# Linear attention on one core: contexts in bursts of two steps, and a tile's five jobs in two places

## The edit

The contexts of two steps are computed in one burst, behind the scores of the first and third steps, for which `aw` has a third buffer (steps 1 and 3 share one). The five jobs are put in front of the features of two steps: the query and key projections in step 0, and the value projection, the output projection and the transposes in step 2. The query projection writes the bank of the contexts, and the output projection a bank of diagonal scores. ScalarE's and VectorE's orders follow.

```diff
@@ -195,7 +195,8 @@
         qk_part = [sb("qk_high", [P, 2, T], F32R), sb("qk_low", [P, 2, T], F32R)]
 
         qk_stack = sb("qk_stack", [P, 2, GROUPS, T], F32R)
-        aw = [sb(f"aw{i}", [P, NSEQ, 2, 2, AW]) for i in range(2)]
+        aw_odd = sb("aw_odd", [P, NSEQ, 2, 2, AW])
+        aw = [sb("aw_zero", [P, NSEQ, 2, 2, AW]), aw_odd, sb("aw_two", [P, NSEQ, 2, 2, AW]), aw_odd]
         ctxT = [sb(f"ctxT{i}", [P, T]) for i in range(2)]
         ctxv = sb("ctxv", [P, T])
         den = sb("den", [P, T])
@@ -222,7 +223,8 @@
         DIAG_BANK = [[bk[2], bk[3]], [bk[0], bk[1]]]
         CROSS_BANK = [bk[4], bk[5]]
         Q_BANK, KEY_BANK = [bk[0], bk[4]], [bk[1], bk[5]]
-        JOB_BANK = bk[2]
+        JOB_BANK, WOUT_BANK = bk[2], bk[3]
+        AW_FREED = (-1, 0, 0, 1)
         PY_BANK, PTOK_BANK = bk[3], bk[6]
         C_BANK = bk[6]
 
@@ -543,9 +545,9 @@
 
                 for e in range(2):
                     act.wait_ge(cross_psum, 2 * (GROUPS * i + g) + e + 1)
-                    if e == 0 and not (first and g < 2):
-                        act.wait_ge(aw_used, GROUPS * i + g - 1)
-                    nc.scalar.copy(aw[g % 2][:, :, e, :, P:S],
+                    if e == 0 and not first or e == 0 and g == 3:
+                        act.wait_ge(aw_used, SETS * i + AW_FREED[g])
+                    nc.scalar.copy(aw[g][:, :, e, :, P:S],
                                    CROSS_BANK[e][:, :].rearrange("p (b y t) -> p b y t", b=NSEQ, y=2)).then_inc(cross_ready, 1)
 
             def qk_high(i, a, src=X_BANK):
@@ -557,7 +559,7 @@
                                      bias=bqk_sb[:, a:a + 1]).then_inc(qk_high_ready, 1)
 
             def ctx_copy(i, o, first=False):
-                act.wait_ge(aw_used, GROUPS * i + 2 * (o + 1))
+                act.wait_ge(aw_used, SETS * i + o + 1)
                 if not first:
                     act.wait_ge(placed, 16 * PLACES * i)
                 if not first and o == 1:
@@ -571,18 +573,20 @@
 
             def attn_body(i, after, first=False, second=False, before_last=False, last=False):
                 for g in range(GROUPS):
+                    if g == 0 and not last:
+                        qk_high(i + 1, 0, C_BANK)
                     if g < 3:
                         features(i, g + 1, first)
                     elif not last:
                         features(i + 1, 0, False)
+                    if g == 0 and not last:
+                        qk_high(i + 1, 1)
                     if first and g == 1:
                         normalise(NT + 2, 2)
                     if g == 2 and not last:
                         rows_copied(i + NT + 2, xnTh if before_last else anTh)
                     if g == 3 and not (before_last or last):
                         normalise(i + NT + 3, after)
-                    if g < 2 and not last:
-                        qk_high(i + 1, g)
                     cross_copied(i, g, first)
                     if g == 0 and not first:
                         ctx_copy(i - 1, 1, second)
@@ -1111,9 +1115,9 @@
                 for b in range(NSEQ):
                     for e in range(2):
                         dve.wait_ge(diag_psum, 4 * (GROUPS * i + g) + 2 * b + e + 1)
-                        if b == 0 and e == 0 and not (first and g < 2):
-                            dve.wait_ge(aw_used, GROUPS * i + g - 1)
-                        blocks = aw[g % 2][:, b, e, :, :].rearrange("p y (k t) -> p y k t", t=P)[:, :, 0:3:2, :]
+                        if b == 0 and e == 0 and (g == 3 or not first):
+                            dve.wait_ge(aw_used, SETS * i + AW_FREED[g])
+                        blocks = aw[g][:, b, e, :, :].rearrange("p y (k t) -> p y k t", t=P)[:, :, 0:3:2, :]
                         V.tensor_tensor(blocks, DIAG_BANK[b][e][:, :].rearrange("p (y k t) -> p y k t", y=2, k=2),
                                         causal[:, :].unsqueeze(1).unsqueeze(1).to_broadcast([P, 2, 2, P]),
                                         ALU.mult).then_inc(diag_ready, 1)
@@ -1169,17 +1173,19 @@
             def attn_body(i, par, after, first=False, second=False, before_last=False, last=False):
 
                 for g in range(GROUPS):
-                    if g == 1 and not last:
+                    if g == 0 and not last:
+                        qk_low(i + 1, 0, C_BANK)
+                    if g == 2 and not last:
                         values(i + 1, 1 - par)
+                    if g == 2 and not (first or second):
+                        attn_finished(i - 2, i - 2, WOUT_BANK)
                     if g < 3:
                         key_features(i, g + 1, first)
                     elif not last:
                         key_features(i + 1, 0, False)
                     diag_masked(i, g, first)
-                    if g < 2 and not last:
-                        qk_low(i + 1, g)
-                    if g == 3 and not (first or second):
-                        attn_finished(i - 2, i - 2)
+                    if g == 0 and not last:
+                        qk_low(i + 1, 1)
                     if g == 2 and not (before_last or last):
                         dve.wait_ge(shift_ready, i + 1)
                         stats(i + NT + 3, after)
@@ -1435,7 +1441,7 @@
                     pe.wait_ge(diag_ready, 4 * GROUPS * NT)
                 ffn_hidden(t, 0, odd)
                 if first:
-                    context(NT - 1, GROUPS - 1, 1, False)
+                    contexts(NT - 1, 1, 1)
                 else:
                     ffn_output(u - 1, 5)
                 ffn_hidden(t, 1, odd)
@@ -1470,10 +1476,10 @@
                     for k in range(5, K2):
                         ffn_output(u, k)
 
-            def projected(i):
+            def projected(i, dst=X_BANK):
                 pe.wait_ge(ctxn_ready, i + 1)
                 for r in range(SUB):
-                    last = mm(X_BANK[:, r * P:(r + 1) * P], ctxnT[:, r * P:(r + 1) * P], wout_p[:, :],
+                    last = mm(dst[:, r * P:(r + 1) * P], ctxnT[:, r * P:(r + 1) * P], wout_p[:, :],
                               start=True, stop=True)
                 last.then_inc(attn_psum, 1)
 
@@ -1525,62 +1531,56 @@
                             if b == 1 and y == 1:
                                 last.then_inc(cross_psum, 1)
 
-            def context(i, g, par, first):
-
-                o, y = divmod(g, 2)
-                if g == 0:
+            def contexts(i, o, par):
+
+                if o == 0:
                     pe.wait_ge(v_ready, i + 1)
-                if y == 0 and not (first and g == 0):
-                    pe.wait_ge(ctxT_ready, SETS * i + o)
-                pe.wait_ge(diag_ready, 4 * (GROUPS * i + g + 1))
-                pe.wait_ge(cross_ready, 2 * (GROUPS * i + g + 1))
-                for b in range(NSEQ):
-                    for half in range(2):
-                        for j in range(HG):
-                            scored = aw[g % 2][:, b, j % 2, j // 2, :]
-                            at = y * 2 * HG * VW + (o * HG + j) * VW
-                            keys = v_aug[par][:, 2 * b + half, at:at + VW]
-                            rows = slice(j * VW, (j + 1) * VW)
-                            if half == 0:
-                                mm(C_BANK[rows, b * S:(b + 1) * S], keys, scored[:, 0:S], start=(y == 0 and b == 0),
-                                   stop=False, tile_position=(0, j * VW), skip_group_check=True)
-                            else:
-                                last = mm(C_BANK[rows, b * S + P:(b + 1) * S], keys, scored[:, S:AW], start=False,
-                                          stop=True, tile_position=(0, j * VW), skip_group_check=True)
+                pe.wait_ge(ctxT_ready, SETS * i + o)
+                pe.wait_ge(diag_ready, 4 * (GROUPS * i + 2 * o + 2))
+                pe.wait_ge(cross_ready, 2 * (GROUPS * i + 2 * o + 2))
+                for y in range(2):
+                    for b in range(NSEQ):
+                        for half in range(2):
+                            for j in range(HG):
+                                scored = aw[2 * o + y][:, b, j % 2, j // 2, :]
+                                at = y * 2 * HG * VW + (o * HG + j) * VW
+                                keys = v_aug[par][:, 2 * b + half, at:at + VW]
+                                rows = slice(j * VW, (j + 1) * VW)
+                                if half == 0:
+                                    mm(C_BANK[rows, b * S:(b + 1) * S], keys, scored[:, 0:S], start=(y == 0 and b == 0),
+                                       stop=False, tile_position=(0, j * VW), skip_group_check=True)
+                                else:
+                                    last = mm(C_BANK[rows, b * S + P:(b + 1) * S], keys, scored[:, S:AW], start=False,
+                                              stop=True, tile_position=(0, j * VW), skip_group_check=True)
                 last.then_inc(aw_used, 1)
 
-            def jobs_before(i, g, last):
-
```

(56 more changed lines are left out.)

## What the kernel has to compute

```
x = x + 0.5 * ffn(layernorm(x))
qkv = layernorm(x) @ Wqkv.T + bqkv            # 16 heads of 8 channels
for each chunk of 128 tokens (two per sequence):
    qp, kp = relu(q @ proj), relu(k @ proj)   # 64 features a head
    aw  = (qp @ kp.T) * lower_triangle
    out = (qp @ kv_state + aw @ v) / (qp . k_state + sum(aw) + 1e-6)
x = x + out @ Wout.T + bout
x = x + 0.5 * ffn(layernorm(x))
```

## The kernel as it stood

| | |
|---|---|
| time, median of three runs | 912.49 us (911.39 to 914.82) |
| profiled execution | 913.23 us, its span 911.5 us |
| PE busy | 875.0 us, 96% |
| DVE busy | 696.8 us, 76% |
| ACT busy | 569.9 us, 63% |
| POOL busy | 444.4 us, 49% |
| stretch 450 to 500 us (attention) | PE 49.72, DVE 39.98, ACT 31.46 us busy, granted clock 1.00, DMA share 0.41 |

### Its profile

The page is one execution under the profiler, slowest core; times in us unless marked ns, Lnnn a source line. Parts: engine busy times, 40 slices in busy tenths (PEclk is TensorE's granted clock), DMA queues, the critical chain, the costliest instruction groups (busy, mean ns, idle before and its releaser), DMA issues.

```text
span 911.5 us, 25681 instructions
## 1 busy us (share of the span) xinstructions
PE 875.0 (96%) x8466; PEld 628.1 (69%) x8466; DVE 696.8 (76%) x1998; ACT 569.9 (63%) x1071; POOL 444.4 (49%) x504
## 2 busy tenths in 40 slices
PE   1999999999998999999999999999999999999997
PEld 1565566566665777777777777877786777777775
DVE  6888888866667778778777878887778777777774
ACT  1465666555454766666666666666546787787775
POOL 8345343799951121322112222222017888888884
PEclk9999999999999999999999999999999999999999
DMA  8200000000003344343333444444410000000000
GB/s 202 47 0 12 0 0 0 1 0 0 0 0 93 95 117 115 99 108 98 99 99 101 115 115 98 109 115 115 107 35 24 24 23 12 23 23 12 23 23 24
DMA packets 46789, 52.56 MB, mean 58 GB/s; under 512 B 8032, under 2 KB 25952, under 8 KB 46752
## 3 DMA queue, kind: packets, MB, share of 16 engines
q1 hardware_dynamic: 44736, 51.60, 21.7%
q10 hardware_dynamic: 2016, 0.47, 0.3%
HBM read 5.58 MB, written 4.19 MB: 11 GB/s over the span
## 4 chain that ended last, share of the span: by engine, by line
PE 85%; DVE 6%; ACT 4%; issue 2%; POOL 2%; DMA 1%; SPq 1%; POOLq 0%; DVEq 0%; ACTq 0%
PE bank L1512 13%; PE bank L1294 7%; PE bank L1545 6%; PE bank L1296 6%; PE bank L1295 6%; PE bank L1327 6%; PE bank L1523 6%; PE bank L1368 6%; PE bank L1493 4%; PE bank L1428 3%; PE bank L1548 3%; PE bank L1289 3%; PE bank L1424 2%; PE bank L1426 2%; PE bank L1425 2%
## 5 line engine op out<-in xcount | busy, mean ns | idle before, releaser
L1117 DVE TENSOR_TENSOR aw<-bank,causal 128x512 f32<-128x512 f32 x256 | 159.1, 684 | 48.5 <-PE bank L1512 47.5
L1512 PEld LDWEIGHTS bank<-qf,kf 64*128 64x128 f32 x2048 | 123.6, 189 | 19.6 <-issue 6.7
L1512 PE MATMUL bank<-qf,kf 64*128 64x128 f32 x2048 | 135.8, 279 | 1.3 <-DVE kf L1167 1.0
L548 ACT COPY aw<-bank 128x512 f32<-128x512 f32 x128 | 68.8, 590 | 76.2 <-PE bank L1523 76.2
L722 POOL TENSOR_TENSOR anTl<-xnT,anTh 128x512 fp32r<-128x512 f32 x14 | 18.0, 1287 | 192.2 <-ACT anTh L570 192.2
L531 ACT ACTIVATE qf<-bank 128x512 f32<-128x512 f32 x128 | 69.4, 595 | 51.7 <-PE bank L1493 51.6
L703 POOL TENSOR_TENSOR ez<-two,z 128x32 f32<-128x32 f32 x16 | 94.0, 5874 | 8.1 <-DVE z L1080 8.1
L811 POOL TENSOR_TENSOR ez_all<-two,z_all 128x32 f32 x16 | 86.7, 5449 | 1.0 <-DVE z_all L1007 1.0
L1545 PE MATMUL bank<-aw,v_aug 128*32 128x256 f32 x1024 | 80.2, 385 | 0.0
L1327 PE MATMUL bank<-qf,w_clean 128*128 128x512 f32 x128 | 69.7, 629 | 0.0
L1523 PE MATMUL bank<-qf,kf 64*128 64x128 f32 x1024 | 68.1, 272 | 0.0
(11 more groups left out here) (227 smaller groups left out, 2223.2 us busy)
## 6 DMA issues: line engine op xcount, KB each, us to landing
qk_stack<-qk_high SPq DMA_DIRECT2D x128, 128.0 KB, 2.7
qk_stack<-qk_low SPq DMA_DIRECT2D x128, 128.0 KB, 2.7
den<-ctxT SPq DMA_DIRECT2D x32, 128.0 KB, 2.1
ctxv<-ctxT SPq DMA_DIRECT2D x32, 128.0 KB, 2.0
out_x<-x_all SPq DMA_DIRECT2D x16, 256.0 KB, 2.3
x_all<-in_L_attn_x SPq DMA_DIRECT2D x7, 512.0 KB, 7.1
w_clean<-in_L_ffn_W SPq DMA_DIRECT2D x2, 256.0 KB, 3.9
x_all<-in_L_attn_x SPq DMA_DIRECT2D x2, 256.0 KB, 5.9
```

Of the source, the lines that this page charges most:

```text
L548: nc.scalar.copy(aw[g % 2][:, :, e, :, P:S], CROSS_BANK[e][:, :].rearrange("p (b y t) -> p b y t", b=NSEQ, y=2)).then_inc(cross_ready, 1)
L1117: V.tensor_tensor(blocks, DIAG_BANK[b][e][:, :].rearrange("p (y k t) -> p y k t", y=2, k=2), causal[:, :].unsqueeze(1).unsqueeze(1).to_bro ...
L1512: last = mm(DIAG_BANK[b][e][:, at:at + P], k[rows, cols], q[rows, cols], start=True, stop=True)
```

## On the chip

About level: a run takes 0.44% more time than it did.

The changed kernel takes 916.22 us (median of 5 runs, 915.08 to 917.44) against 911.59 us of the kernel before on the same chip (median of 5): ratio 1.0044, interval 1.0023 to 1.0065. The change makes the kernel slower, by about 4.6 us in the medians, where 907 us were forecast.

What follows compares the result with a forecast made beforehand. TensorE was taken to set the attention stage's pace at 24.7 us a tile. About 0.95 us gained less 0.6 us lost nets 0.35 us a tile, some 5 us over 14 full tiles: 907 us, range 899 to 916.

Steps and rivals of the forecast that it cites:

- Step 1: TensorE in an attention tile: fewer array-shape passes and the transposes' shorter wait gain together about 0.95 us a tile.
- eight fewer passes between array shapes: TensorE in each tile: 8 passes between full jobs, 64-row products and 32-column contexts instead of 16, removing 0.8 us.
- the transposes' wait: TensorE in each tile: moving the transposes away from the contexts, where they wait behind VectorE's low part, gives 0.16 us.
- Step 2: Scores' second half in each tile: waiting for VectorE's rectified keys, with no job between, costs about 0.6 us.
- the one named: Scores' second half waiting for VectorE's rectified keys: 2.23 us against 2.06 us, so 0.17 us in two more steps.
- The net: Each attention tile: about 0.95 us gained less about 0.6 us lost leaves 0.35 us.
- Step 3: Whole kernel: the net gives some 5 us over 14 full tiles; loading, both feed-forward stages and transfers keep their time.
- The other side that was named: Two short steps: VectorE's lag and ScalarE's copies cost every step another 0.25 us, about 921 us; slower by over 0.5%: 0.17.

## Looking back

### Why the prediction was wrong

**The main cause.** The change puts the high part of the next tile's queries ahead of the rectified features on ScalarE. That part must wait for the stacking transfers of the tile that is running, the DMA transfers that read its buffer. In a steady tile these have landed; in the first tile they land at about 295 us, nearly 4 us after the features are there, and TensorE waited 4.76 us inside its first scores and then ran the rest of the step at a lower clock. With the old order put back in the first tile alone the changed kernel took 909.87 us instead of 916.22; with the new order in the first tile alone the kernel before took 916.42 us instead of 912.31.

**Step 1, what TensorE gains in a tile: right.** The forecast was 0.95 us a tile from eight fewer passes between array shapes and from the transposes' wait. From start to start in the timelines, the five jobs of a tile hold TensorE 4.55 us before and 4.01 us after, the contexts 5.92 and 5.47 us: 0.99 us. For instance the second projection's first product now follows 0.23 us behind the one before it (514.65 to 514.88 us), without the 0.1 us of a change of shape. The Trainium skill, "TensorEngine Tiling (Array Packing)", section "Key Properties", says that a change of tiling mode drains TensorE. The traces agree that a change costs time, and give the price, about 0.1 us each; the page names none.

**Step 2, what a tile loses to the rectified keys: right in its sum, partly by luck.** The forecast was 0.6 us. The diagonal scores hold TensorE 7.71 us a tile before and 8.15 us after, features and cross scores 0.22 us more: 0.66 us. The first step's scores take 2.33 us, those of the two steps without jobs 2.23 to 2.24 us, against 2.06 us, as forecast. What came in the third step was another wait than the one named: its scores start 1.02 us behind the features, not 0.57, until VectorE has emptied the banks that the value and the output projection wrote; its scores then take 2.06 us instead of the 2.23 us of before. That is some 0.25 us more than was counted on, and a gain that was not counted on makes up for it: the other three steps' features, with a job behind them before, held TensorE 0.66 to 0.67 us and now hold it 0.57 to 0.58 us, 0.26 us in all. One such row of before is this one, and the job behind it started at 512.38 us:

```profile
511.71 0.74 PE L1493 MATMUL bank<-qk_stack,proj_parts 64*128 64x512 f32 x4
```

The net, 0.33 us a tile, is the forecast's 0.35 us.

**Step 3, "some 5 us over 14 full tiles; loading, both feed-forward stages and the transfers keep their time": this step failed.** It multiplied a steady tile by 14 and took the ends as free. The transfers did keep their time; what the forecast put at nothing is the wait for them in front of the features.
- The first tile: 5.2 us in the traces. With the old order put back there, the value projection starts at 300.28 instead of 305.69 us, and the start of the stage differs by only 0.24 us.
- The last tile: it has no projections, value product or transposes of a next tile, and with contexts in bursts neither the step in front of it nor its own last step has work behind the scores. VectorE's four maskings (2.48 us) then hold TensorE for 1.17 and 0.99 us. With contexts one step at a time at the end alone, both waits went and the kernel took 913.89 us instead of 916.22; the stretch behind the last value projection was 2.1 us shorter.
- The third to the fifth tile: the query halves wait for transfers again, 1.17, 0.79 and 0.61 us on ScalarE, and TensorE waits 2.85 us in all for the features behind them. From the second tile's value projection to the fifth's it is 75.03 us, and 74.22 us before. In the kernel before ScalarE waited for such transfers too (0.89 and 0.43 us), behind the features, and TensorE did not; the one wait of 1.00 us that TensorE had there is of another kind, for key features that stood behind two reciprocals of VectorE (1.73 us). That stacking now stands behind transfers that wait for the later contexts is so in every tile, and the later ones do not wait. What these three have and the later ones do not is one slow issue of a stacking transfer in each, 1.17, 1.30 and 1.64 us where the others take 0.61 to 0.67 us. This was read from the trace and not tried by itself, and what slows the issue stays open.

Against these stand the steady tiles: the ten from the fifth tile's value projection to the fifteenth's take 243.85 us instead of 246.98, 3.1 us less.

**The other side that was named** was VectorE lagging in the two short steps of every tile, with 921 us. In a steady tile it did not happen; the jobs at the head of the next step cover it. It happens where they are missing, at the last tile.

**What could have been read.** The wait was in the trace of before: ScalarE idle 3.00 us for a transfer ahead of the query half at 295.17 us, with the features of the first tile at 290.60 us, ahead of it in program order. The forecast was worked out from a steady tile alone.

### What to carry to other kernels

When work moves within an engine's program order, ask of each wait it brings along when that wait ends in the first and in the last iteration, not only in a steady one; a wait that costs nothing there can stand ahead of the critical work here. Price the iterations that lack some of the jobs with the jobs taken out. Here a gain of 0.33 us in each of a dozen iterations was undone by one wait of 5 us in the first, and a first iteration with an order of its own gave it back.

### What the runs showed of the hardware

The gap on TensorE cost more than its length. These are the gap and the stretch behind it in the changed kernel, and the same part of the tile with the first tile's order put back (length, busy us of PE, PEld, DVE, ACT and POOL, granted clock, DMA share, GB/s):

```profile
292.48:297.25 4.77, 0.01 (x1) 0.03 (x1) 1.49 (x3) 2.21 (x5) 0.00 (x0) 1.00 0.24 58
297.25:301.00 3.75, 3.68 (x32) 3.40 (x32) 2.83 (x5) 0.59 (x2) 0.00 (x0) 0.55 0.00 0
```

```profile
295.00:301.00 6.00, 4.33 (x58) 4.05 (x59) 4.49 (x7) 5.27 (x12) 0.00 (x0) 1.00 0.28 65
```

After 4.77 us without work the granted clock was 0.55 over 3.75 us, that is 1.2 GHz for most of it instead of 2.4, and the cross scores took 1.96 us instead of 1.06. With the short waits of 1.17 and 1.20 us the clock stayed at 1.00. The Trainium skill, "TensorE: Matmul & The Clock Gate", section "Part 1: The HAM clock gate", says that the lower clock is the default and activity releases it; the trace agrees.

The kernel before lost clock in its first tile as well. TensorE waited 1.86 us there for the rectified keys (the first row, from its timeline), and from 292 to 294 us the granted clock was 0.50 (the second row, a stretch as above):

```profile
290.06 0.74 PE L1493 MATMUL bank<-qk_stack,proj_parts 64*128 64x512 f32 x4 [1.86 <-DVE kf L1167]
292.00:294.00 2.00, 2.00 (x17) 1.84 (x18) 0.00 (x0) 0.18 (x1) 0.00 (x0) 0.50 0.59 136
```

Its first scores held TensorE 2.91 us, where they hold it 2.03 us in the changed kernel with the old order in its first tile. There the two projections go ahead of these features; TensorE waited 1.31 us in front of them, and the granted clock was 1.00 from 290 to 294 us. In these traces this is a gain of the change that the forecast did not have.
